# A graph network's sort and edge stage: b2 added in place in PSUM, sorted slots in three reused regions with adjacent rows, and a fourth buffer for rows read back and turned

## The chip, the cores and the metric

One core of one Trainium2 chip runs the program. The time is device microseconds of one execution. The engines are TensorE (PE, with its weight loads as PEld), VectorE (DVE), ScalarE (ACT), GpSimd (POOL) and SyncE (SP, which only issues DMAs).

## What is computed

Six message-passing layers over 5000 nodes and 165000 edges sorted by destination, 100 attributes an edge, 128 features a node; then a residual and a layer norm:

```python
for l in range(6):
    W = ssp(edge_attr @ mlp_w1[l] + mlp_b1[l]) @ mlp_w2[l] + mlp_b2[l]   # ssp(x) = softplus(x) - log 2
    W = W * C[:, None]                    # C: cosine cutoff of the edge's length
    xf = h @ conv_w1[l]
    msg = xf[src] * W
    agg = segment_sum(msg, dst, 5000)
    h = h + (ssp(agg @ conv_w2[l] + conv_b2[l]) @ lin_w[l] + lin_b[l])
out = layernorm(x + h)
```

## The kernel before

**Units.** Edges go in units of 512 (4 tiles of 128). There are 323 units: 14 windows of 23 and a rest of one. In a window the first 10 units are sorted by source block (125 nodes) before the layers begin, into 10 sorted units and one spill unit of at most 3 tiles of edges that found no room. The other units stay as they are ("near" units). A layer has 337 steps: 140 sorted, 14 spill and 183 near ones.

**The sort.** The list `prep_order` is an order written out by hand, which each engine walks through. For every window DVE ranks the edges (`rank` to `rank_slots`, with cumulative counts from small matmuls in p_near) and gives each a slot number, slot_no. For every unit ("rec") ACT loads attributes (L822), PE transposes them (L1431), ACT joins them with four meta values (LO, REL, CUT, SRC) to records of 104 floats (L841, L843), and POOL scatters them row by row to slot_rows in DRAM, one indirect DMA a tile (L778). slot_rows has rows for every window; SP clears a window's rows from a tile of zeros (L580, 4 stores of 572 KB), for window w+1 during window w, so that unused slots have cutoff 0. After a window's scatters have landed, its 11 units are read back ("post"): SP loads 512 rows (L602), each partition getting 4 rows that lie 128 rows apart; PE transposes them (L1439); ACT copies row LO (L850) and the turned record (L851); DVE makes one-hot columns times cutoff (`hots`, L1143) and the source picks (L1153). SP stores the one-hots (L607), the attributes (L612) and the picks (L616). Buffers: 3 of `back`, 3 of `turned`, 3 of `hots_new`. ACT may fill `turned` again when the store of three units ago has landed (attr_out). All SP issues are on one queue, in order: back(q), then hots_store(q-2), then store(q-3). DVE also makes the near units' one-hots (L1162, L1168), and a first projection of the nodes runs beside.

**The layers.** A step u on PE: lin(u+2) into p_lin (L1457), edge_w(u), the second product, into p_w (L1466), scatter(u-1), the sum of messages by one-hots into p_near (L1491) or p_win (L1502), and for sorted units pick_x(u), the gather of xf by a product with one-hot picks into p_xg (L1476). ACT does three activations on p_lin (L873 to L877). DVE: the softplus sum of u+1 (L1202), bias_w(u), p_w + b2 into w_edge in SBUF (L1193), message(u), w_edge times xg or p_xg (L1217), and the addition of p_near to agg_t for u-1 (L1229). For near and spill units xg comes by indirect DMAs of POOL, one a tile, 774 a layer (L795), with 8 buffers; POOL begins a layer's gathers when all of the former layer's xf is stored. p_w, w_edge and msg have two buffers each. edge_w(u) waits for bias_w(u-2) and for the softplus of u. Node work is spread over the steps behind the last edge of each group of 500 nodes.

## Time and profile before

| what | us |
|---|---|
| median of 3 runs | 7259.71 (7258.52 to 7260.85) |
| profiled execution | 7271.28 |
| its span | 7269.4 |
| busy: PE, DVE, ACT, POOL | 6367.2, 5102.8, 4347.5, 5157.6 |

A "share" of DMA is the mean busy share of the core's 16 DMA engines. The clock is TensorE's granted one, 1.00 being 2.4 GHz. An idle time stands with what ended it. An SP issue shown as long is one in which SP could not go on.

### The profile page before, as it was taken

The page shows a single profiled execution, that of the slowest core. Times are in us where ns is not written, and L with a number is a line of the kernel's source. Part 1 is how long each engine was busy: PE and PEld are TensorE (multiplying, and loading weights), DVE is VectorE, ACT ScalarE, POOL GpSimd, SP SyncE. Part 2 cuts the span into 40 slices and gives each one's busy share as a digit, 9 for nine tenths or more (in the row PEclk, how much of TensorE's full clock was granted, in tenths as well). Part 3 has the DMA queues.
Part 4 walks back from the last instruction along what each step waited for, and adds up shares of the span by engine and source line. Part 5 has one row for each costly group of instructions (what it writes and reads, how often), then busy time and mean ns, then how long its engine had stood idle before and what let it go on. Part 6 is the DMA issues. An engine that isn't in the chain of part 4 may idle for free. (4 is left out here: it accounts for less than half of the span.)

```text
span 7269.4 us, 212313 instructions
## 1 busy us (share of the span) xinstructions
PE 6367.2 (88%) x74697; PEld 4966.3 (68%) x74697; DVE 5102.8 (70%) x9045; ACT 4347.5 (60%) x7015; POOL 5157.6 (71%) x5220
## 2 busy tenths in 40 slices
PE   2433349999999999989999899999899999899997
PEld 1222227777777777777777677777677777677775
DVE  7665646777767777767777677777677777677776
ACT  1222226666666666656666666666566666566665
POOL 5555637777767777767777677777677777677774
PEclk7555559999999999999999999999999999999998
DMA  6888877777767777767777676777677776677765
GB/s 187 244 241 248 251 218 213 212 210 213 213 187 208 211 210 212 213 181 210 213 212 213 184 208 204 213 213 211 179 213 210 211 212 206 188 213 211 213 211 183
DMA packets 1062383, 1526.85 MB, mean 210 GB/s; under 512 B 253657, under 2 KB 617629, under 8 KB 1061013
## 3 DMA queue, kind: packets, MB, share of 16 engines
q1 hardware_dynamic: 844054, 1131.96, 50.2%
q0 software_dynamic: 166528, 334.50, 17.8%
q10 hardware_dynamic: 50750, 46.60, 2.1%
q8 instruction: 633, 10.37, 0.6%
q14 instruction: 418, 3.42, 0.1%
HBM read 1299.55 MB, written 215.52 MB: 208 GB/s over the span
## 5 line engine op out<-in xcount | busy, mean ns | idle before, releaser
L795 POOL DMA_INDIRECT xg<-xf_rows,src_all x4392 | 4308.5, 981 | 1553.6 <-issue 1383.0
L1466 PEld LDWEIGHTS p_w<-w_sb,ssp 128*128 128x128 f32 x16008 | 2117.2, 192 | 960.6 <-issue 840.5
L1457 PE MATMUL p_lin<-attr_sb,w_sb 101*128 101x512 f32 (+1 forms) x4048 | 2152.9, 613 | 72.7 <-DVE ssp L1202 27.9
L873 ACT ACTIVATE x_act<-p_lin 128x512 f32<-128x512 f32 (+1 forms) x2024 | 1197.4, 592 | 1668.7 <-PE p_lin L1457 1649.0
L1466 PE MATMUL p_w<-w_sb,ssp 128*128 128x128 f32 x16008 | 2125.5, 275 | 0.0
L1193 DVE TENSOR_TENSOR w_edge<-p_w,b_all 128x512 f32<-128x512 f32 (+1 forms) x2022 | 1379.3, 682 | 590.8 <-PE p_w L1466 519.3
L877 ACT ACTIVATE x_act<-x_act,half_col 128x512 f32<-128x512 f32 (+1 forms) x2024 | 1452.3, 718 | 71.1 <-issue 5.4
L1202 DVE SCALAR_TENSOR_TENSOR ssp<-p_lin,x_act 128x512 f32<-128x512 f32 (+1 forms) x2023 | 1375.2, 680 | 24.4 <-ACT x_act L877 14.8
L875 ACT ACTIVATE x_act<-x_act 128x512 f32<-128x512 f32 (+1 forms) x2024 | 1267.6, 626 | 64.1
L1502 PE MATMUL p_win<-slot_hot,msg 128*128 128x168 f32 x7224 | 1186.5, 307 | 8.9 <-DMA slot_hot<-slot_hots 4.9
L1502 PEld LDWEIGHTS p_win<-slot_hot,msg 128*128 128x128 f32 x7224 | 1049.3, 191 | 10.1 <-DMA slot_hot<-slot_hots 5.1
L1217 DVE TENSOR_TENSOR msg<-w_edge,xg 128x512 f32<-128x512 f32 (+1 forms) x1182 | 809.4, 685 | 266.6 <-DVE w_edge L1193 127.9
L778 POOL DMA_INDIRECT slot_rows<-rec,slot_no x560 | 586.7, 1048 | 409.3 <-ACT rec L843 250.4
L1217 DVE TENSOR_TENSOR msg<-w_edge,p_xg 128x512 f32<-128x512 f32 x840 | 577.4, 687 | 309.0 <-PE p_xg L1476 290.9
L1457 PEld LDWEIGHTS p_lin<-attr_sb,w_sb 101*128 101x128 f32 x4048 | 645.8, 192 | 166.5 <-issue 89.9
L1476 PE MATMUL p_xg<-xf_parts,pick 125*128 125x128 bf16 x10080 | 712.1, 221 | 3.3 <-DVE xf_parts L1268 3.0
L1476 PEld LDWEIGHTS p_xg<-xf_parts,pick 125*128 125x128 bf16 x10080 | 575.5, 98 | 39.5 <-issue 3.6
L1491 PE MATMUL p_near<-onehot,msg 128*32 128x32 f32 x35136 | 504.8, 199 | 69.4 <-DVE agg_t L1229 52.0
L1491 PEld LDWEIGHTS p_near<-onehot,msg 128*32 128x32 f32 x35136 | 385.7, 112 | 207.2 <-issue 58.7
L1229 DVE TENSOR_TENSOR agg_t<-p_near,agg_t 128x32 f32 x1098 | 210.9, 192 | 336.6 <-issue 330.0
L1143 DVE TENSOR_SCALAR hots_new<-node_no,back 128x168 f32<-128x168 f32 x616 | 193.3, 376 | 292.0 <-DMA back<-slot_rows 286.3
L1439 PE MATMUL p_xg<-ident,back 128*104 128x128 f32 x308 | 82.2, 423 | 308.8 <-DMA back<-slot_rows 308.8
(147 smaller groups left out, 2438.2 us busy)
## 6 DMA issues: line engine op xcount, KB each, us to landing
slot_hot<-slot_hots SPq DMA_DIRECT2D x844, 336.0 KB
attr_sb<-attr_t SPq DMA_DIRECT2D x1101, 200.0 KB
attr_sb<-slot_attr SPq DMA_DIRECT2D x843, 200.0 KB
pick<-slot_pick SPq DMA_DIRECT2D x844, 125.0 KB
onehot<-near_hot SPq DMA_DIRECT2D x1102, 64.0 KB
xg<-xf_rows,src_all POOLq DMA_INDIRECT x4392
slot_hots<-hots_new SPq DMA_DIRECT2D x154, 336.0 KB, 9.0
slot_rows<-zeros SPq DMA_DIRECT2D x56, 572.0 KB, 7.2
```

The lines of the kernel that those rows point to most:

```text
L795: nc.gpsimd.indirect_dma_start(out=xg[g % XG_BUFS][:, t * P:(t + 1) * P], out_offset=None, in_=xf_rows[p], in_offset=bass.IndirectOffsetOn ...
L873: nc.scalar.activation(x, p_lin[s][:, 0:width(u)], ACT.Abs).then_inc(abs_done, 1)
L875: nc.scalar.activation(x, x, ACT.Exp, scale=-1.0).then_inc(exp_done, 1)
L877: nc.scalar.activation(x, x, ACT.Ln, bias=half_col[:, :], scale=0.5).then_inc(ln_done, 1)
L1193: nc.vector.tensor_tensor(w_edge[turn(p, u)][:, 0:width(u)].rearrange("p (t f) -> p t f", f=P), p_w[turn(p, u)][:, 0:width(u)].rearrange(" ...
L1202: nc.vector.scalar_tensor_tensor(out=ssp[s][:, 0:width(u)], in0=p_lin[s][:, 0:width(u)], scalar=0.0, in1=x_act[s][:, 0:width(u)], op0=ALU. ...
L1217: nc.vector.tensor_tensor(msg[turn(p, u)][:, cols], w_edge[turn(p, u)][:, cols], x[:, cols], ALU.mult).then_inc(msg_done, 1)
L1457: nc.tensor.matmul(p_lin[s][:, 0:width(u)], w1[w], attr_sb[j][0:lin_rows, 0:width(u)], start=True, stop=True).then_inc(lin_done, 1)
L1466: mm = nc.tensor.matmul(p_w[s][:, cols], ssp[s][:, cols], w2[p], start=True, stop=True)
L1476: mm = nc.tensor.matmul(p_xg[:, t * P:(t + 1) * P], pick[b % G_BUFS][0:BLOCK, t * TILE:(t + 1) * TILE], xf_parts[p][0:BLOCK, steps[u][2] * ...
L1491: mm = nc.tensor.matmul(p_near[f:f + STRIP, 0:NEAR], msg[s][:, t * TILE + f:t * TILE + f + STRIP], onehot[a % HOT_BUFS][:, t, :], start=(t ...
L1502: mm = nc.tensor.matmul(p_win[:, 0:SPAN], msg[s][:, t * TILE:(t + 1) * TILE], slot_hot[j][:, t, :], start=(u == first_of[w] and t == 0), s ...
```

## The change

slot_rows shrinks to three regions, used in turn by windows (w modulo 3) and cleared once, by 33 stores of 208 KB from a part of a `hots_new` buffer. POOL waits, before it scatters window w, until the units of window w-3 have been turned and made into one-hots. As a region then holds old rows, DVE keeps `held`, for each slot whether its window filled it (from the block sums, spread by one more matmul, and the spill count), and multiplies the cutoffs read back by it. Slot numbers are laid out so that a partition's four rows (three in a spill unit) lie next to each other: the read-back takes them as one piece. Spill units are read, turned and stored with three tiles. `back` and `turned` have four buffers. In the layers bias_w of near and spill units writes p_w in place, message reads it there, and edge_w(u) waits for message(u-2) instead of bias_w(u-2). At the very end one semaphore of the norm is replaced by another.

The diff, with context left out:

```diff
@@ -42,13 +42,14 @@
-BACK_BUFS = 3
-TURNED_BUFS = 3
+BACK_BUFS = 4
+TURNED_BUFS = 4
...
-ZERO_PARTS = 4
+ZERO_PARTS = 11
+REGIONS = 3
@@ -158,8 +159,7 @@
-    slots = wins * slot_units * UNIT
-    slot_rows = nc.dram_tensor("slot_rows", [slots, REC], F32, kind="Internal").ap()
+    slot_rows = nc.dram_tensor("slot_rows", [REGIONS * slot_units * UNIT, REC], F32, kind="Internal").ap()
@@ -237,6 +237,10 @@
+            four_no = early("four_no", [P, wt])
+            slot_at = early("slot_at", [P, SPILL_TILES])
+            held = early("held", [P, wins, src_blocks + SPILL_TILES])
+            cut_held = [early(f"cut_held{j}", [P, UNIT_TILES]) for j in range(2)]
@@ -262,7 +266,7 @@
-            zeros = early("zeros", [P, slot_units * UNIT_TILES * REC // ZERO_PARTS])
+            zeros = hots_new[-1][:, :, :].rearrange("p t c -> p (t c)")[:, 0:slot_units * UNIT_TILES * REC // ZERO_PARTS]
@@ -316,7 +320,7 @@
-        slots_zeroed = [sem(f"slots_zeroed{i}") for i in range(2)]
+        slots_zeroed = [sem(f"slots_zeroed{i}") for i in range(REGIONS)]
@@ -519,8 +522,8 @@
-                if i == 2 and w + 1 < wins:
-                    prep_order.append(("zero", w + 1))
+                if w == 0 and i % 3 == 1 and i // 3 + 1 < REGIONS:
+                    prep_order.append(("zero", i // 3 + 1))
@@ -552,6 +555,8 @@
+        held_at = slice(2 * src_blocks, 3 * src_blocks)
+
@@ -573,12 +578,10 @@
-                if w >= 2:
-                    sp.wait_ge(slots_zeroed[w % 2], 16 * ZERO_PARTS * (w // 2))
...
-                    sp.dma_start(rows[part * some:(part + 1) * some, :].rearrange("(p r) c -> p (r c)", p=P), zeros[:, :]
-                                 ).then_inc(slots_zeroed[w % 2], 16)
+                    sp.dma_start(rows[part * some:(part + 1) * some, :].rearrange("(p r) c -> p (r c)", p=P), zeros
+                                 ).then_inc(slots_zeroed[w], 16)
@@ -599,17 +602,19 @@
                         sp.wait_ge(hots_made, n - BACK_BUFS + 1)
-                    sp.dma_start(back[n % BACK_BUFS][:, :, :],
-                                 slot_rows[n * UNIT:(n + 1) * UNIT, :].rearrange("(t p) c -> p t c", p=P)
+                    first = (w % REGIONS * slot_units + i) * UNIT
+                    sp.dma_start(back[n % BACK_BUFS][:, 0:tiles_in(i), :].rearrange("p t c -> p (t c)"),
+                                 slot_rows[first:first + tiles_in(i) * TILE, :].rearrange("(p t) c -> p (t c)", t=tiles_in(i))
...
                     sp.wait_ge(hots_made, n + 1)
-                    sp.dma_start(slot_hots[n], hots_new[n % HOTS_BUFS][:, :, :].rearrange("p t c -> p (t c)")
+                    some = tiles_in(slot_list[n][1])
+                    sp.dma_start(slot_hots[n, :, 0:some * SPAN], hots_new[n % HOTS_BUFS][:, 0:some, :].rearrange("p t c -> p (t c)")
...
                     sp.wait_ge(turned_copied, n + 1)
-                    sp.dma_start(slot_attr[n], turned[n % TURNED_BUFS][META:REC, :]).then_inc(attr_out[n % TURNED_BUFS], 16)
+                    sp.dma_start(slot_attr[n, :, 0:tiles_in(i) * TILE], turned[n % TURNED_BUFS][META:REC, 0:tiles_in(i) * TILE]).then_inc(attr_out[n % TURNED_BUFS], 16)
@@ -766,11 +771,15 @@
             pool.wait_ge(ones_ready, ATTR_BUFS)
-            nc.gpsimd.memset(zeros[:, :], 0.0).then_inc(zeros_ready, 1)
+            nc.gpsimd.memset(zeros, 0.0).then_inc(zeros_ready, 1)
...
                 if i == 0:
-                    wait_alone(pool, "pool", slots_zeroed[w % 2], 16 * ZERO_PARTS * (w // 2 + 1))
+                    if w < REGIONS:
+                        wait_alone(pool, "pool", slots_zeroed[w], 16 * ZERO_PARTS)
+                    else:
+                        wait_alone(pool, "pool", back_turned, (w - REGIONS + 1) * slot_units)
+                        wait_alone(pool, "pool", hots_made, (w - REGIONS + 1) * slot_units)
@@ -847,8 +856,9 @@
-                    nc.scalar.copy(lo_row[n % TURNED_BUFS][:, :], p_back[n % 2][LO:LO + 1, :])
-                    nc.scalar.copy(turned[n % TURNED_BUFS][0:REC, :], p_back[n % 2][0:REC, :]).then_inc(turned_copied, 1)
+                    cols = slice(0, tiles_in(slot_list[n][1]) * TILE)
+                    nc.scalar.copy(lo_row[n % TURNED_BUFS][:, cols], p_back[n % 2][LO:LO + 1, cols])
+                    nc.scalar.copy(turned[n % TURNED_BUFS][0:REC, cols], p_back[n % 2][0:REC, cols]).then_inc(turned_copied, 1)
@@ -967,6 +977,8 @@
+            for t in range(SPILL_TILES):
+                stepped(nc.vector.tensor_scalar(slot_at[:, t:t + 1], row_no[:, :], float(SPILL_TILES), float(t), ALU.mult, ALU.add))
@@ -1023,6 +1035,7 @@
+                stepped(nc.vector.tensor_reduce(four_no[:, :], at_least[:, :, UNIT_TILES:src_blocks:UNIT_TILES], AX.X, ALU.add))
@@ -1033,6 +1046,7 @@
+                stepped(nc.vector.tensor_scalar(held[:, w, 0:src_blocks], p_near[:, held_at], row_no[:, :], None, ALU.is_gt))
@@ -1050,9 +1064,14 @@
-                    out=slot_f[:, :], in0=block_no[:, :], scalar=float(TILE), in1=rank_of[:, :], op0=ALU.mult, op1=ALU.add))
+                    out=slot_f[:, :], in0=rank_of[:, :], scalar=float(UNIT_TILES), in1=block_no[:, :], op0=ALU.mult, op1=ALU.add))
+                stepped(nc.vector.scalar_tensor_tensor(
+                    out=slot_f[:, :], in0=four_no[:, :], scalar=float(UNIT - UNIT_TILES), in1=slot_f[:, :],
+                    op0=ALU.mult, op1=ALU.add))
...
+                stepped(nc.vector.tensor_scalar(held[:, w, src_blocks:], slot_at[:, :], p_near[:, src_blocks + 1:src_blocks + 2],
+                                                None, ALU.is_lt))
@@ -1062,7 +1081,7 @@
-                    out=slot_no[:, w, :], in0=slot_f[:, :], scalar=float(w * slot_units * UNIT), in1=slot_d[:, :],
+                    out=slot_no[:, w, :], in0=slot_f[:, :], scalar=float(w % REGIONS * slot_units * UNIT), in1=slot_d[:, :],
@@ -1137,13 +1156,20 @@
                     dve.wait_ge(back_loaded[j], 16 * (n // BACK_BUFS + 1))
+
+                    c = cut_held[n % 2]
+                    some, at = tiles_in(i), i * UNIT_TILES
+                    stepped(nc.vector.tensor_tensor(c[:, 0:some], back[j][:, 0:some, CUT], held[:, w, at:at + some], ALU.mult))
...
                         dve.wait_ge(hots_out[k], 16 * (n // HOTS_BUFS))
-                    for t in range(UNIT_TILES):
+                    if n == HOTS_BUFS - 1:
+                        for zeroed in slots_zeroed:
+                            dve.wait_ge(zeroed, 16 * ZERO_PARTS)
+                    for t in range(some):
                         last = nc.vector.tensor_scalar(hots_new[k][:, t, :], node_no[:, :], back[j][:, t, REL:REL + 1],
-                                                       back[j][:, t, CUT:CUT + 1], ALU.is_equal, ALU.mult)
+                                                       c[:, t:t + 1], ALU.is_equal, ALU.mult)
                     if i >= SORTED:
-                        last = nc.vector.tensor_copy(spill_src[:, w * SPILL + i - SORTED, :], back[j][:, :, SRC])
+                        last = nc.vector.tensor_copy(spill_src[:, w * SPILL + i - SORTED, 0:some], back[j][:, 0:some, SRC])
@@ -1182,17 +1208,22 @@
                     dve.wait_ge(stored_j, 16 * len(those[j::len(stored)]))
-            for j in range(2):
-                dve.wait_ge(slots_zeroed[j], 16 * ZERO_PARTS * (wins // 2))
+            for zeroed in slots_zeroed:
+                dve.wait_ge(zeroed, 16 * ZERO_PARTS)
             nc.vector.tensor_reduce(far_flag[:, :], far_parts[:, :], AX.X, ALU.max).then_inc(flag_ready, 1)
+
+
+            def weights_of(s, u):
+                return w_edge[s] if is_sorted(u) else p_w[s]
...
                     dve.wait_ge(w_done, done(m, p, u))
+                    s = turn(p, u)
                     nc.vector.tensor_tensor(
-                        w_edge[turn(p, u)][:, 0:width(u)].rearrange("p (t f) -> p t f", f=P),
-                        p_w[turn(p, u)][:, 0:width(u)].rearrange("p (t f) -> p t f", f=P),
+                        weights_of(s, u)[:, 0:width(u)].rearrange("p (t f) -> p t f", f=P),
+                        p_w[s][:, 0:width(u)].rearrange("p (t f) -> p t f", f=P),
@@ -1213,9 +1244,9 @@
                         x = xg[g % XG_BUFS]
-                    cols = slice(0, width(u))
-                    nc.vector.tensor_tensor(msg[turn(p, u)][:, cols], w_edge[turn(p, u)][:, cols], x[:, cols], ALU.mult
-                                            ).then_inc(msg_done, 1)
+                    s = turn(p, u)
+                    nc.vector.tensor_tensor(msg[s][:, 0:width(u)], weights_of(s, u)[:, 0:width(u)], x[:, 0:width(u)],
+                                            ALU.mult).then_inc(msg_done, 1)
@@ -1392,7 +1422,8 @@
-                nc.tensor.matmul(p_near[:, 0:src_blocks], below[:, :], block_sum_b[:, :], start=True, stop=True
+                nc.tensor.matmul(p_near[:, 0:src_blocks], below[:, :], block_sum_b[:, :], start=True, stop=True)
+                nc.tensor.matmul(p_near[:, held_at], ones_b[:, :], block_sum_b[:, :], start=True, stop=True
@@ -1435,7 +1466,7 @@
-                    for t in range(UNIT_TILES):
+                    for t in range(tiles_in(slot_list[n][1])):
@@ -1459,7 +1490,7 @@
-                    pe.wait_ge(w_biased, freed(m, p, u, 2))
+                    pe.wait_ge(msg_done, freed(m, p, u, 2))
```

## Rows read from the trace of the kernel before

**Rows 1.** The page's slices of the span, in tenths.

```profile
PE   2433349999999999989999899999899999899997
DMA  6888877777767777767777676777677776677765
```

**Rows 2.** Windows, sort: busy (count) of PE, PEld, DVE, ACT, POOL; clock, DMA, GB/s.

```profile
54.00:115.00 61.00, 13.84 (x72) 11.15 (x72) 46.61 (x63) 9.92 (x29) 47.70 (x42) 0.70 0.44 145
115.00:1064.00 949.00, 369.49 (x1355) 222.87 (x1355) 584.20 (x1195) 237.44 (x585) 539.00 (x519) 0.50 0.82 243
1005.00:1064.00 59.00, 21.59 (x65) 10.85 (x64) 25.32 (x66) 14.54 (x28) 0.00 (x0) 0.50 0.78 216
```

**Rows 3.** SP's queue in order of time, in the sort: start us, duration us.

```profile
604.34 6.61 SPq L580 DMA_DIRECT2D slot_rows<-zeros  x4
611.05 1.27 SPq L602 DMA_DIRECT2D back<-slot_rows  x1
...
1031.89 0.38 SPq L602 DMA_DIRECT2D back<-slot_rows  x1
```

**Rows 4.** DMA view of 115:1064: queue's packets, MB, share; issues, KB each, landing.

```profile
q1 hardware_dynamic: 167369, 175.21, 62.0%
...
back<-slot_rows SPq DMA_DIRECT2D x154, 208.0 KB, 9.3
slot_rows<-zeros SPq DMA_DIRECT2D x44, 572.0 KB, 7.0
```

**Rows 5.** GpSimd's groups, whole trace: count, busy us, mean ns, idle before.

```profile
L795 POOL DMA_INDIRECT xg<-xf_rows,src_all x4392 | 4308.5, 981 | 1553.6 <-issue 1383.0 <-DMA xf_rows<-xf_now 141.6 <-DVE msg L1217 29.0
L778 POOL DMA_INDIRECT slot_rows<-rec,slot_no x560 | 586.7, 1048 | 409.3 <-ACT rec L843 250.4 <-issue 158.9
L795 POOL DMA_INDIRECT xg<-xf_rows,spill_src x252 | 254.9, 1012 | 76.8 <-issue 76.8
```

**Rows 6.** Timeline, the first scatter of a record.

```profile
54.74 1.42 POOL L778 DMA_INDIRECT slot_rows<-rec,slot_no  x1 [46.47 <-ACT rec L843]
```

**Rows 7.** Windows from a layer's first gathered message to its last, the first and fourth layer.

```profile
1090.00:2088.00 998.00, 981.66 (x12135) 779.87 (x12133) 728.41 (x1258) 675.21 (x1053) 752.31 (x766) 1.00 0.71 211
...
4158.00:5163.00 1005.00, 983.12 (x12108) 779.49 (x12108) 727.27 (x1255) 671.38 (x1047) 757.17 (x769) 0.99 0.70 207
```

**Rows 8.** Waits in 4480:4520: us in total, times, longest.

```profile
DVE msg L1217 <- DMA xg<-xf_rows,src_all: 4.0, 4, 3.3
```

**Rows 9.** The window 4480:4520.

```profile
4480.00:4520.00 40.00, 36.81 (x445) 28.80 (x444) 25.50 (x45) 24.38 (x38) 30.49 (x32) 0.91 0.65 196
```

**Rows 10.** DMA view of 1300:2070, SP's queue in the layers.

```profile
q1 hardware_dynamic: 82698, 120.47, 49.7%
```

**Rows 11.** Waits in 100:1000, the longest.

```profile
ACT lo_row L850 <- DMA slot_attr<-turned: 607.1, 124, 14.1
```

**Rows 12.** The page's groups of VectorE in the layers: count, busy, mean ns, idle before.

```profile
L1193 DVE TENSOR_TENSOR w_edge<-p_w,b_all 128x512 f32<-128x512 f32 (+1 forms) x2022 | 1379.3, 682 | 590.8 <-PE p_w L1466 519.3
...
L1202 DVE SCALAR_TENSOR_TENSOR ssp<-p_lin,x_act 128x512 f32<-128x512 f32 (+1 forms) x2023 | 1375.2, 680 | 24.4 <-ACT x_act L877 14.8
...
L1217 DVE TENSOR_TENSOR msg<-w_edge,xg 128x512 f32<-128x512 f32 (+1 forms) x1182 | 809.4, 685 | 266.6 <-DVE w_edge L1193 127.9
...
L1217 DVE TENSOR_TENSOR msg<-w_edge,p_xg 128x512 f32<-128x512 f32 x840 | 577.4, 687 | 309.0 <-PE p_xg L1476 290.9
...
L1229 DVE TENSOR_TENSOR agg_t<-p_near,agg_t 128x32 f32 x1098 | 210.9, 192 | 336.6 <-issue 330.0
```

**Rows 13.** VectorE's groups in 54:1080, the reduce that the new one is like.

```profile
L1025 DVE TENSOR_REDUCE block_no<-at_least 128x40 f32<-128x1560 bf16 x13 | 23.0, 1771 | 0.0
```

**Rows 14.** Timeline of a layer's start: start, duration, what, idle before.

```profile
2119.34 0.69 DVE L1217 TENSOR_TENSOR msg<-w_edge,xg 128x512 f32<-128x512 f32 x1 [0.19 <-DVE w_edge L1193]
2119.39 1.45 POOL L795 DMA_INDIRECT xg<-xf_rows,src_all  x1 [0.30 <-issue]
...
2121.15 0.94 POOL L795 DMA_INDIRECT xg<-xf_rows,src_all  x1 [0.31 <-issue]
```

## What the change should do

> **What bounds the kernel now.** I read the page's slices first, then the windows, SP's queue, and for the layers POOL against PE. They show two stages: a short one in which TensorE (PE) is mostly idle while the DMA engines are at eight tenths, and a long flat one in which PE is full [rows 1]. The windows put the sort between 0 and about 1079 us and the six layers behind it.
>
> In the sort, the stretch 115:1064, where records are read back, has DMA at 0.82, PE at 39%, VectorE (DVE) at 62% and POOL at 57% [rows 2]. SP's own timeline shows issues back to back, and each issue takes 1.3 us or more, four zero stores 6.6 us [rows 3]. The same read-back issue takes 0.38 us in a lull near the end [rows 3], so otherwise the full queue holds SP back. SP's queue alone fills 62.0% of sixteen engines [rows 4]. In 1005:1064 POOL has nothing left to do and DMA is still at 0.78 [rows 2]. So the sort is set by what SP's queue has to move. POOL is the next candidate: its 560 scatters take 586.7 us with 158.9 us between them, 746 us, and it waits 250.4 us for ACT's records [rows 5]. It begins at 54.7 us [rows 6].
>
> In the layers there are two candidates. POOL never stops: 4308.5 + 254.9 us of gathers, 1459.8 us between them (the start's idle time in it) and almost no wait for a free buffer, 29.0 us [rows 5]. For six layers that is about 1000 us each. PE is busy 981.7 of the 998 us from the first gathered message of the first layer to its last, at full clock [rows 7]. Which of them sets the pace is told by who waits. The first layer's stretch has no message that waits for a gather, and it takes 998 us; the others take 995 to 1005 us [rows 7]. So PE sets the pace and POOL runs one or two units ahead of it. The exception is instructive: in 4480:4520 messages wait 4.0 us for gathers [rows 8]; PE is busy 36.8 of these 40 us and the granted clock is 0.91 [rows 9], so part of them ran at 1.2 GHz after PE had idled. That layer is the one of 1005 us.
>
> **The zero stores.** Before, every one of 14 windows has its own stretch of slot_rows, cleared by 4 stores of 572 KB. Now there are three regions, cleared once by 33 stores of 208 KB. To price it I need the cost of a packet and of a byte on one queue. SP's queue in the sort: 0.620 x 949 us x 16 engines = 9414 engine-us for 167369 packets and 175.21 MB [rows 4]. In the layers (1300:2070): 0.497 x 770 x 16 = 6123 engine-us for 82698 packets and 120.47 MB [rows 10]. Two equations give 10.8 ns a packet and 43.4 ns a kilobyte (an estimate from these two rows). In 115:1064 there are 44 stores [rows 4] of 128 packets of 4576 B: 5632 x 0.209 us = 1179 engine-us, 74 us of all sixteen engines. The 22 new stores of regions 1 and 2 are issued before unit 5 of the first window. They cost 2816 x 0.083 us / 16 = 15 us of engines in 54:115, where DMA is at 0.44 [rows 2], so they hide; were that cover gone they would cost those 15 us. The mask that replaces the clearing comes below.
>
> **Rows read back.** Each of 154 reads took 512 packets of 416 B; now it takes 128 of 1664 B (1248 B in a spill unit). By the same two prices: 78848 x 28.9 ns = 2279 engine-us before, about 1604 after, 42 us of sixteen engines. No row shows a 1664 B packet alone, so the bounds are nothing, if only bytes count, and 42 us. I take 42, because the prices come from rows that hold just this mix. Below nothing is excluded, since the bytes fall and no packet is added. Storing three of four tiles in 14 spill units drops 14 x 84 KB = 1.2 MB of slot_hots and some slot_attr, 5 us of engines.
>
> **The sum for the sort.** 74 + 42 + 5 = 121 us of engines. 949 x 0.818 = 776 us of work stand in the stretch; 655 remain. At an unchanged share of 0.82 that takes 801 us, 148 us less. But POOL now comes close. From 115 to 1005 us it had 539 us of scatters and some 150 us between them, 77% of 890; in 135 us less that is 91%. Two nearly full resources disturb each other, so I take a share of 0.80: 655 / 0.80 = 819 us, a gain of **130 us**. For the bounds I take the two shares that the rows show at the edges of such stretches: 0.74, below the tail's 0.78, gives 885 us (gain 64), and 0.86, above the 0.82, gives 762 us (gain 187). POOL's floor is lower: 54.7 + 746 + a last window of reads of about 59 us = 860 us, against 1064 - 130 = 934.
>
> The fourth buffer for reads changes nothing by itself: SP's earlier wait for the third last one-hot store already holds it back. The fourth for turned rows lets ACT wait for the fourth last attribute store rather than the third last; ACT waits 607 us for these [rows 11], but the ring in front of that store is full, so it changes who waits and not what is moved. I give it 5 us, between 0 and what a fuller SP queue could return. Sort: **-135 us**.
>
> **Work added in the sort.** Per window DVE gets a reduce of 360 elements (between the 192 ns of a 32-element sum [rows 12] and the 1771 ns of a 1560-element reduce [rows 13]; near 0.6 us by their slope), three operations of 3 to 40 elements at about 0.19 us, and PE one small matmul. Per read-back DVE gets one product of 4 elements, at most 0.19 us. That is 14 x 1.2 + 154 x 0.19 = 46 us, beside 584 us of 949 [rows 2]; 630 of 814 us is 77%, so it hides; without that cover 46 us. Only the first window's share, with the three set-up operations, about 1.5 us, lies on the path to the first scatter. POOL's new waits at a window (rows of the window three before turned and read) stand ahead of its scatters alone, and ACT has made window w's first record after its copies for w-3, so they are met. DVE's one wait for all zeroing stands at the third read-back, when the last zero store has long been issued; rank work behind it isn't held. Nothing for both.
>
> **The layers.** b2 is added in place in PSUM for the 197 units of a layer with gathered rows; the message then reads PSUM and xg instead of two SBUF tiles. PE's wait of edge_w(u) for the message of u-2 instead of its bias is free: scatter(u-2), one turn earlier on PE, has already waited for it. The timeline shows what is won: a gather that starts 0.05 us into msg<-w_edge,xg takes 1.45 us where the next but one takes 0.94 [rows 14]. The mean is 981 ns [rows 5], so about 0.04 us x 774 = 30 us of POOL in a layer. PE is the bound, so only the waits for gathers go: against the first layer's 998 us the other five lose 3, 0, 7, 0 and -3 us, 7 in all (the first layer's and the 1005 us one are shown [rows 7]); DVE's waits for gathers in the whole trace are about 89 us, some 33 of them the first unit of a layer, which stays. Bounds 0 and 50 us, I take **-12**.
>
> The Trainium skill says (SBUF — State Buffer, two separate sides) that VectorE and GpSimd lock one port pair against each other while a VectorE instruction has two SBUF inputs. The 1.45 us row agrees. The same skill (VectorE: DVE Perf Modes, TRN2 errata) charges 120 cycles rather than 58 for a PSUM source, 65 ns more a message. The products with and without a PSUM source take 687 and 685 ns [rows 12], so the trace does not bear it out; by the page DVE would get 77 us more over 1182 messages, hidden.
>
> No row shows DVE writing PSUM. Nearest are the same add into SBUF, 682 ns, and the softplus sum and products, 680 to 687 ns [rows 12]. I take no change. As bounds I let the add and the product together move by 0.69 us either way, one such operation; that is hidden, since a near unit costs DVE 0.68 x 2 + 0.19 of gap [rows 14] + 0.685 + 0.19 + 0.30 of issue before the sum [rows 12] = 2.73 us, a sorted one 2.24, with 197 and 140 of them in a layer 2.53 on average, against 998 / 337 = 2.96 us of PE.
>
> **The sum.** Profiled execution 7271.3 us (span 7269.4): -135 - 12 + 1.5 = 7125.8. It lies 11.6 us above the runs' median, so the forecast is 7114, I say **7113 us**.
>
> **Rivals.** (A) In the sort the chain POOL - ACT - DMA landing comes first and the freed engine time stays idle: gain 64 us or less, down to some 20; then 7190 to 7235. For it: POOL at 91%. Against: it waits for ACT, which waits for stores. (B) POOL is the bound of the layers. Then 30 us x 6 = 180 us go in place of the 12: 6945. The skill's port page gives this result if nothing else limits. Against it: PE 98% busy and the first layer's stretch. (C) DVE writes PSUM slower. It decides from a rise of (2.96 - 2.53) / 0.585 = 0.74 us a gathered unit, as DVE then passes PE. At a rise of 1.1 us it costs 0.36 x 1182 = 426 us, less 135: about 7550, slower than before; up to a rise of 0.85 us the sort still pays for it. (D) The clearing was hidden and the sort stays: about 7250, no change.
>
> **Chances.** Forecast 0.75, A 0.12, B 0.04, C 0.04, D 0.05. Forecast's own range is 7040 to 7190; it holds most of what lies between the bounds 7022 and 7196, and A's edge touches it. A measurement tells about 0.2% (15 us) from no change. Faster: forecast, A and B, 0.91; same: D, 0.05; slower: C, 0.04.
>
> **What would show it.** Right: first gather of the layers near 945 us instead of 1079; SP still back to back; DMA near 0.8 in the sort; each gather 0.94 us; layers of 1020 to 1025 us. Wrong: SP idle and POOL without waits in the sort (A); layers near 995 us (B); adds of well over 1 us (C).

## The result

| | median us | range, runs | ratio to before [95%] |
|---|---|---|---|
| before | 7260.28 | 7258.52 to 7262.55, 4 | |
| after | 7141.80 | 7131.69 to 7144.56, 4 | 0.9834 [0.9817, 0.9851] |

The profiled execution of the kernel after took 7144.56 us, its span 7142.4. The forecast was 7113 us in 7040 to 7190. The sum of the steps came close, but its two halves did not. The first gather of the layers splits a trace into the sort (all before it) and the layers (from it to the end of the span):

| us | before | after | difference | forecast |
|---|---|---|---|---|
| first gather (sort) | 1079.3 | 1004.7 | -74.6 | -135 + 1.5 |
| from there to the end (layers) | 6190.1 | 6137.7 | -52.4 | -12 |

In this pair of traces the sort gave a little over half of what was expected of it and the layers four times as much. The experiments below look for both causes. Single traces say nothing on small differences. Four traces of the changed sort (after, after_again, e1, e7) have their first gather between 991.0 and 1005.4 us, two of the old one (before, e6) at 1079.3 and 1068.4. The layers took 6137.7 to 6150.5 us in the ten traces that add b2 in place in PSUM and 6190.0 to 6191.5 in the three with all four gathers that add it in SBUF (before, e1, e11). The 52.4 us of the table is therefore the top of a range that begins at 40.

### The profile page after: what moved, and what is told of

It is laid out like the page before. It is cut to its first block and busy times, and to the rows that moved or that the text cites. A ratio compares the mean times of both kernels' runs of the same rounds, so it can differ in the third digit from the quotient of the medians.

```text
span 7142.4 us, 212533 instructions
## 1 busy us (share of the span) xinstructions
PE 6353.3 (89%) x74697; PEld 4957.2 (69%) x74697; DVE 5148.2 (72%) x9244; ACT 4356.0 (61%) x7015; POOL 4993.5 (70%) x5220
## 5 line engine op out<-in xcount | busy, mean ns | idle before, releaser
L804 POOL DMA_INDIRECT xg<-xf_rows,src_all x4392 | 4154.1, 946 | 1646.0 <-issue 1337.8
L1224 DVE TENSOR_TENSOR p_w<-p_w,b_all 128x512 f32<-128x512 f32 (+1 forms) x1182 | 814.1, 689 | 297.1 <-PE p_w L1497 227.8
L1248 DVE TENSOR_TENSOR msg<-p_w,xg 128x512 f32<-128x512 f32 (+1 forms) x1182 | 806.6, 682 | 214.6 <-DVE p_w L1224 136.8
L787 POOL DMA_INDIRECT slot_rows<-rec,slot_no x560 | 594.0, 1061 | 333.7 <-ACT rec L852 178.5
L1248 DVE TENSOR_TENSOR msg<-w_edge,p_xg 128x512 f32<-128x512 f32 x840 | 577.7, 688 | 308.5 <-PE p_xg L1507 283.6
L1224 DVE TENSOR_TENSOR w_edge<-p_w,b_all 128x512 f32<-128x512 f32 x840 | 576.2, 686 | 285.4 <-PE p_w L1497 284.8
L1260 DVE TENSOR_TENSOR agg_t<-p_near,agg_t 128x32 f32 x1098 | 210.9, 192 | 336.7 <-issue 332.0
L1470 PE MATMUL p_xg<-ident,back 128*104 128x128 f32 x301 | 80.3, 421 | 271.9 <-DMA back<-slot_rows 271.7
```

The source lines that it names most:

```text
L804: nc.gpsimd.indirect_dma_start(out=xg[g % XG_BUFS][:, t * P:(t + 1) * P], out_offset=None, in_=xf_rows[p], in_offset=bass.IndirectOffsetOn ...
L1224: nc.vector.tensor_tensor(weights_of(s, u)[:, 0:width(u)].rearrange("p (t f) -> p t f", f=P), p_w[s][:, 0:width(u)].rearrange("p (t f) -> ...
L1248: nc.vector.tensor_tensor(msg[s][:, 0:width(u)], weights_of(s, u)[:, 0:width(u)], x[:, 0:width(u)], ALU.mult).then_inc(msg_done, 1)
```

## The profile after

Windows, sort, columns as in [rows 2]:

```profile
54.00:115.00 61.00, 14.84 (x74) 11.96 (x74) 50.95 (x77) 9.98 (x29) 45.66 (x40) 1.00 0.33 101
115.00:990.00 875.00, 365.40 (x1353) 219.14 (x1353) 617.55 (x1381) 245.57 (x587) 548.32 (x521) 0.52 0.77 231
```

The first gather, from POOL's timeline:

```profile
1004.70 0.98 POOL L804 DMA_INDIRECT xg<-xf_rows,src_all  x1 [69.39 <-issue]
```

The DMA view of 115:990, against [rows 4], with SP's queue (q1), POOL's (q0) and ACT's (q10):

```profile
DMA packets 136197, 202.40 MB, mean 231 GB/s; under 512 B 17269, under 2 KB 83832, under 8 KB 136088
q1 hardware_dynamic: 101767, 146.65, 54.6%
q0 software_dynamic: 16705, 27.83, 13.4%
q10 hardware_dynamic: 17680, 27.45, 9.3%
```

SP's queue moved 28.6 MB and 65602 packets less than in [rows 4]. Work in the stretch, as share times length: 0.818 x 949 = 776 us of a mean engine before, 0.773 x 875 = 676 after. So the transfers did become cheaper by 100 us (121 forecast), but the time fell by 75 only and the share fell with it, from 0.82 to 0.77. DVE's added work is in 617.55 us of 875, 71%. One thing did get worse: SP's own waits for what other engines had yet to finish (one-hots, turned rows, landed scatters) add up to 160 us of these 875, against 108 of the 949 before. The largest entry of each, before and after:

```profile
SPq L607 <- DVE hots_new L1143: 29.8, 25, 4.4
SPq L612 <- DVE hots_new L1169: 48.8, 32, 5.6
```

SP's timeline at the place of [rows 3] (start, duration, and the long entry is time in which SP could not go on):

```profile
603.62 1.67 SPq L606 DMA_DIRECT2D back<-slot_rows  x1
605.33 2.79 SPq L612 DMA_DIRECT2D slot_hots<-hots_new  x1
608.16 0.57 SPq L617 DMA_DIRECT2D slot_attr<-turned  x1
608.78 0.94 SPq L621 DMA_DIRECT2D slot_pick<-pick_new  x1
609.82 0.76 SPq L606 DMA_DIRECT2D back<-slot_rows  x1
```

SP is back to back here. In this unit attributes and picks go in 0.6 to 0.9 us, in the next in 1.2 and 1.3. POOL by lines (count, busy and mean ns, idle before and its releaser), against [rows 5]:

```profile
L804 POOL DMA_INDIRECT xg<-xf_rows,src_all x4392 | 4154.1, 946 | 1646.0 <-issue 1337.8
L787 POOL DMA_INDIRECT slot_rows<-rec,slot_no x560 | 594.0, 1061 | 333.7 <-ACT rec L852 178.5
```

Gathers fell from 981 to 946 ns each. The waits of the layers (engine and line that waits, for what, us in all, times, the longest) show who used this. Before, from 1075 us on:

```profile
DVE w_edge L1193 <- PE p_w L1466: 519.3, 809, 8.7
DVE msg L1217 <- DMA xg<-xf_rows,src_all: 75.2, 60, 6.2
PE p_near L1491 <- DVE agg_t L1229: 52.0, 43, 4.0
POOL xg L795 <- DVE msg L1217: 29.0, 95, 0.3
```

After, from 1000 us on:

```profile
DVE w_edge L1224 <- PE p_w L1497: 284.8, 394, 6.5
DVE p_w L1224 <- PE p_w L1497: 227.8, 430, 1.9
POOL xg L804 <- DMA xf_rows<-xf_now: 230.0, 5, 47.2
POOL xg L804 <- DVE msg L1248: 80.0, 232, 3.0
DVE msg L1248 <- DMA xg<-xf_rows,src_all: 27.7, 21, 5.6
```

Messages wait for gathers 28 us rather than 75, and PE waits 20 us rather than 52 for the addition of a sum (L1229, now L1260). Instead POOL waits: 80 us for a free xg, 230 us for the next layer's xf (141.6 before). It finishes a layer early. PE in two stretches of layers, windows with columns as above, against [rows 7]:

```profile
1300.00:2000.00 700.00, 697.14 (x8627) 553.29 (x8626) 519.59 (x896) 480.60 (x750) 508.38 (x538) 1.00 0.72 211
2034.00:3023.00 989.00, 977.87 (x12108) 776.41 (x12108) 728.16 (x1256) 671.44 (x1047) 727.82 (x769) 1.00 0.72 210
```

And DVE's operations in question (L1224 adds b2, in place and into SBUF; L1248 is the message):

```profile
L1224 DVE TENSOR_TENSOR p_w<-p_w,b_all 128x512 f32<-128x512 f32 (+1 forms) x1182 | 814.1, 689 | 297.1 <-PE p_w L1497 227.8
L1248 DVE TENSOR_TENSOR msg<-p_w,xg 128x512 f32<-128x512 f32 (+1 forms) x1182 | 806.6, 682 | 214.6 <-DVE p_w L1224 136.8
L1224 DVE TENSOR_TENSOR w_edge<-p_w,b_all 128x512 f32<-128x512 f32 x840 | 576.2, 686 | 285.4 <-PE p_w L1497 284.8
```

Writing PSUM costs 689 ns against 686 for SBUF, so rival C had no ground.

## The experiments

Ratios are to the kernel before, run on the same chip beside each; its median differed between chips (7260.8 to 7270.9 us).

### Parts of the change undone: e1 to e4

Before the kernel 7270.92 us (7 runs) on this chip. **e1**, b2 into SBUF again:

```diff
-                return w_edge[s] if is_sorted(u) else p_w[s]
+                return w_edge[s]
...
-                    pe.wait_ge(msg_done, freed(m, p, u, 2))
+                    pe.wait_ge(w_biased, freed(m, p, u, 2))
```

> The changed kernel with b2 added into w_edge in SBUF again for every unit, and edge_w waiting for the bias of two units ago. Theory: the 52 us that the layers lost (from the first gather to the end 6190 us before, 6138 after) came from GpSimd's gathers, which two-SBUF-input products stretch, and from the PE stalls behind late gathers. Then gathers are back near 0.98 us, the layers take about 6190 us and the time is near 7194 us. Rival: the layers gained by something else (the end of the sort, where the data lie); then the time stays at 7142 us within 8 us though the gathers are longer.

Measured: 7191.15 us, 0.9891 [0.9868, 0.9914]; gathers 981 ns, layers 6191.5 us.

```profile
L804 POOL DMA_INDIRECT xg<-xf_rows,src_all x4392 | 4309.4, 981 | 1551.2 <-issue 1375.4
```

With this one edit the gathers' 981 ns and the layers' 6190 us of the kernel before are back. So the whole gain in the layers, 40 to 52 us by the traces, is the in-place addition (with the wait of edge_w that goes with it).

**e2**, three buffers:

```diff
-BACK_BUFS = 4
-TURNED_BUFS = 4
+BACK_BUFS = 3
+TURNED_BUFS = 3
```

> The changed kernel with three buffers for rows read back and turned. Theory of the full queue: the buffers only change who waits; 7137 to 7150 us. Rival, the round trip (the lightened sort is held by the time from issuing a read to the store that needs it): each buffer less shortens what can be in flight, ACT waits again for the third last attribute store, and the sort takes 10 to 30 us more; 7152 to 7172 us.

Measured: 7158.45 us, 0.9844 [0.9822, 0.9866], first gather 1009.2. The buffers give some 5 us at most, within what one sort differs by. The absolute time lies in the rival's range, but the ranges were set on a chip where before took 7260 us, and it took 7271 here; by the ratio, 0.9844 beside 0.9834 and 0.9841 for the whole change, nothing is lost that the runs could show.

**e3**, a partition's rows 128 apart again, in the slot numbers and in the read-back:

```diff
-                    sp.dma_start(back[n % BACK_BUFS][:, 0:tiles_in(i), :].rearrange("p t c -> p (t c)"),
-                                 slot_rows[...].rearrange("(p t) c -> p (t c)", t=tiles_in(i))
+                    sp.dma_start(back[n % BACK_BUFS][:, 0:tiles_in(i), :],
+                                 slot_rows[...].rearrange("(t p) c -> p t c", p=P)
```

> The changed kernel with the slot numbers of before, so that a partition's four rows lie 128 rows apart and are read as packets of 416 B (regions and mask kept, the same number of operations). Theory of the full queue: 42 us of sixteen engines come back, at a share of 0.77 that is 54 us; near 7196 us. Rival, the round trip: the engines have idle time for it and only the landing of a read gets longer; under 20 us more, 7142 to 7162 us.

Measured: 7164.05 us, 0.9845 [0.9821, 0.987], first gather 1018.2. A single trace puts the adjacent rows at 14 us of the sort, which is no more than the sorts differ by. The work of a mean engine came back by 31 us (shares of the queues times length: 0.798 x 888 = 709 in 115:1003, against 678 in 115:990 after), not by 42, and most of it cost no time. The 7196 us of the full queue did not come.

**e4**, 13 times four stores of 572 KB to rows that nothing reads, at the places of the old clearing:

```diff
+                if i == 2 and w + 1 < wins:
+                    prep_order.append(("scratch", w + 1))
...
+                for part in range(4):
+                    sp.dma_start(scratch_rows[...], flat).then_inc(slots_zeroed[0], 16)
```

> The changed kernel with four stores of 572 KB a window put back on SP's queue, at the place where the old zero stores stood, into rows that nobody reads (from a table already in SBUF). Theory of the full queue: 13 x 4 x 128 packets of 4576 B at 0.209 us are 87 us of sixteen engines, at a share of 0.80 about 105 us; near 7247 us. Rival, the round trip: part of it fits into idle engine time, under 55 us more; below 7197 us.

Measured: 7211.2 us, 0.9919 [0.9895, 0.9942], first gather 1052.3, between the two expectations. The same 115:990 as above, and the stretch up to 15 us before the first gather, as in the other kernels:

```profile
115.00:990.00 875.00, 347.45 (x1295) 210.59 (x1295) 593.89 (x1309) 231.88 (x561) 550.36 (x520) 0.50 0.80 248
115.00:1037.00 922.00, 365.83 (x1350) 219.81 (x1351) 617.18 (x1377) 244.27 (x584) 550.36 (x520) 0.50 0.80 247
```

52 stores at the prices of the prediction are 52 x 128 x 0.209 / 16 = 87 us of a mean engine. 8 of the 52 are issued before 115 us, where there was room; in 115:1037 the work of a mean engine is 0.80 x 922 = 738 us, 60 more than after. The sort became 48 us longer (against 1004.7; 61 against the 991 of e1), and the mean share rose from 0.77 to 0.80, so a part of the added transfers ran where engines had been idle. At a mean of 0.77 the sort isn't simply full, nor is it free.

### Which wait holds the sort: e5, and the layers from the other side: e6, e7

The kernel after once more, as the ground for this chip (before: 7266.31 us, 9 runs):

> The changed kernel itself, as the mark for the other kernels on this chip. The runs so far differ by some 10 us from chip to chip in the kernel before as well, so its ratio to the kernel before is wanted beside the others: 0.983 to 0.985.

Measured: 7151.88 us, 0.9841 [0.9828, 0.9854], first gather 1005.4, layers 6141.5.

A rival for the lost gain was the round trip: the page of after shows PE waiting for the rows read back (PE p_xg<-ident,back, 271.7 us), and SP asks for them only one unit ahead of their use. **e5** lets every step behind the read-back come one unit later:

```diff
-while post_at < len(posts) + 3 and (
+while post_at < len(posts) + 4 and (
...
-for what, q in (("back", post_at), ("post", post_at - 1), ("hots", post_at - 1), ("pick", post_at - 2),
-                ("hots_store", post_at - 2), ("store", post_at - 3)):
+for what, q in (("back", post_at), ("post", post_at - 2), ("hots", post_at - 2), ("pick", post_at - 3),
+                ("hots_store", post_at - 3), ("store", post_at - 4)):
```

> The changed kernel with a read-back issued two units ahead of its transposition instead of one (all later steps of the sort's unit one place further back, buffers unchanged at four). Theory of the round trip: ACT and PE, which work in order, wait for a read that was issued one unit of 5.7 us earlier and lands after about 9 us, and POOL's records queue behind that; with two units of lead the wait goes and the sort loses 30 to 60 us; 7085 to 7115 us beside 7142 of the changed kernel. Theory of the full queue: nothing changes, within 8 us.

Measured: 7138.48 us, 0.9822 [0.9808, 0.9835], first gather 1005.5. The reads come a unit earlier, and in the trace the sort stays where it was: ACT waits for the stores of turned rows instead (414 us in 115:900). But this trace is of the slowest of the five runs (7155 us; the others took 7133 to 7144), and the median is 13 us below the changed kernel's, with intervals that just overlap. So the lead may have given some 10 us, more than the 8 allowed for a full queue. The 30 to 60 us of the round trip did not come: it isn't what holds most of the sort.

**e6**, the kernel before with the in-place addition alone (`weights_of`, and edge_w's wait, as in the change):

> The kernel before with the addition of b2 in PSUM alone (for units with gathered rows; edge_w waits for the message of two units ago). Theory: the layers lose 40 to 52 us, the sort stays; ratio to before 0.993 to 0.9945. Rival: the layers gain only together with the new sort; ratio 0.998 to 1.

Measured: 7213.79 us, 0.993 [0.9913, 0.9948]; layers 6143.7, gathers 946 ns:

```profile
L795 POOL DMA_INDIRECT xg<-xf_rows,src_all x4392 | 4153.0, 946 | 1656.1 <-issue 1338.1
```

The edit alone takes 46 us off the layers in this trace (52.5 between the medians), whichever sort stands ahead of it. e1 and e6 together show this from both sides.

**e7**, how much the gathers cost at all. b2 goes into SBUF as in e1, and POOL gathers three of four tiles of a unit, the fourth being filled once with ones, so that part of the messages isn't computed:

```diff
-                            for t in range(tiles_at(u)):
+                            for t in range(3):
```

> The changed kernel with b2 added into SBUF as before and only three of the four gathers of a near unit (the fourth tile of xg holds ones, so those messages are wrong). It takes the gathers' count away and leaves the stretching of a single gather. Theory: GpSimd's pace matters only through messages that wait for rows; with three quarters of the gathers none waits, and the layers take 6138 us as with the sum in PSUM, within 10 us. Rival: the product that reads PSUM is itself what helps VectorE and PE; then the layers stay near 6190 us. If GpSimd alone were the bound of the layers, they would now be near 6 x 750 us plus the ends and PE would have to show below 98% before.

Measured: 7122.39 us, 0.9802 [0.9779, 0.9825], layers 6118.3.

```profile
L807 POOL DMA_INDIRECT xg<-xf_rows,src_all x3294 | 3172.9, 963 | 2379.1 <-DVE msg L1251 1301.7
```

POOL now idles 1302 us for want of a free xg, so it holds nothing up, and the layers take 6118.3, 20 us less than expected of the theory. That is near what PE and DVE need by themselves (a quarter of the gathers' transfers is gone as well, which this run can't tell apart). In the kernel before the gathers thus cost up to 6190.1 - 6118.3 = 72 us, 12 us a layer, and the change takes back 40 to 52 of them.

### Few engines or all: e8 to e11

The theory left for the sort is that transfers aren't spread evenly. The source picks are stored as 125 rows, the attributes as 100, everything else as 128. If a store of 125 rows goes to few of the sixteen engines, these are full while the mean is 0.77. **e8** computes and stores 128 rows of picks, 2.4% more bytes:

```diff
-slot_pick = nc.dram_tensor("slot_pick", [wins * slot_units, BLOCK, UNIT], BF16, kind="Internal").ap()
+slot_pick = nc.dram_tensor("slot_pick", [wins * slot_units, P, UNIT], BF16, kind="Internal").ap()
...
-sp.dma_start(slot_pick[n], pick_new[b % PICK_BUFS][0:BLOCK, :])
+sp.dma_start(slot_pick[n], pick_new[b % PICK_BUFS][:, :])
```

> The changed kernel with the source picks made, and stored in the sort, as 128 rows instead of 125 (the three more rows are zero and nobody reads them). It moves 2.4% more bytes of picks. Theory of the few engines: a DMA of 125 rows is carried by 5 of the 16 engines (16 has no common factor with 125, 5 has) and one of 100 rows by 10, so some engines are full though the mean share is 0.77. The picks' packets of 1024 B are about 840 engine-us, 168 us on each of five engines, and would be 54 us on each of sixteen; the sort then loses 50 to 90 us and the time is 7055 to 7095 us, ratio to before 0.972 to 0.977. Theory of the mean share (all engines alike): nothing gained, 7142 to 7150 us, ratio near 0.984.

Measured (before 7260.8 us here, 9 runs): **7025.19 us**, 7022.08 to 7032.29, 0.9673 [0.9655, 0.9691]; first gather 879.6. Window of e8:

```profile
115.00:865.00 750.00, 351.54 (x1348) 206.74 (x1348) 610.99 (x1375) 244.58 (x584) 555.59 (x520) 0.51 0.85 269
```

Its POOL line of scatters:

```profile
L787 POOL DMA_INDIRECT slot_rows<-rec,slot_no x560 | 602.0, 1075 | 219.0 <-issue 156.6
```

Three more rows a store make the sort 125 us shorter, far more than the 50 to 90 expected. The mean share goes from 0.77 to 0.85. In POOL's row the wait for ACT's records, 178.5 us in after, no longer comes first: 62.1 us are left of it.

The pages of the two profiles hold a hint to how many engines a store runs on. After, then e8:

```profile
DMA packets 999936, 1498.42 MB, mean 210 GB/s; under 512 B 174440, under 2 KB 565540, under 8 KB 998564
DMA packets 1001896, 1498.86 MB, mean 213 GB/s; under 512 B 175980, under 2 KB 567500, under 8 KB 1000524
```

e8 has 1960 packets more, 14 for each of 140 stores. Three are the added rows of 1024 B. The other eleven are under 512 B (1540 in all), and in the trace's packet records they are of 4 B. If each engine that takes a part of a store ends it with one such packet, 125 rows went to 5 engines and 128 go to 16. The times of the packets of 1024 B agree: after never has more than 7 of them under way at once, and more than 5 only for 0.1% of the time in which there are any; e8 has up to 16.

**e9** stores the attributes as 112 rows as well (**e10** also splits the attributes' loads into 96 and 4 rows):

```diff
-slot_attr ... [wins * slot_units, attrs, UNIT]
+slot_attr ... [wins * slot_units, 112, UNIT]
...
-turned[n % TURNED_BUFS][META:REC, ...]
+turned[n % TURNED_BUFS][META:META + 112, ...]
```

> As the kernel with picks of 128 rows, and the turned attributes are stored as 112 rows instead of 100 (the further rows go to rows that nobody reads), 12% more bytes. Theory of the few engines: 100 rows go on 10 engines, 112 on 16; some 1670 engine-us on ten engines become 1870 on sixteen, 167 to 117 us each; 10 to 40 us less than the kernel with picks alone, where GpSimd's 746 us of scatters do not yet end last. Theory of the mean share: 5 to 15 us more.

> As the kernel before in this list, and ACT loads the sort's attributes as 96 rows and 4 rows in two DMAs instead of 100 rows in one. Theory of the few engines: 1170 engine-us leave ten engines for sixteen, 117 to 73 us each, and the further issue costs ACT 0.3 us a unit; 0 to 25 us less, since the scatters' own pace (54.7 + 746 us and the last window's reads) is near. Theory of the mean share: no change or a few us more for the issues.

Measured: e9 **7018.61 us**, 0.9664 [0.9646, 0.9681], first gather 872.8; e10 7021.36, 0.9665 [0.9646, 0.9684], first gather 871.9. Neither differs from e8 by more than the intervals; the 10 to 40 us expected of e9 did not come. The packets were spread all the same: e9 has 2772 more than e8, 18 for each of 154 stores (12 rows and 6 small ones, as from 10 engines to 16), and e10 1400 more than e9 on ACT's queue, 10 for each of 140 loads. But in e9 POOL spends 603.6 us in scatters and 158.3 between them, of the 774 us from its first to its last, so nothing that relieves the DMA engines can give much any more. e9 has the lowest time here, 1.7% less than the change and 3.4% less than before.

**e11** puts the edit of e8 alone into the kernel before:

> The kernel before with one edit: the source picks of a sorted unit are computed and stored as 128 rows instead of 125 (the same edit as the one that took the sort of the kernel after from a first gather at 1005 us to 880). Theory of few engines: a store of 125 rows loads few of the sixteen engines, so those are full, and evenly spread work such as the zero stores lies partly beside them. With the picks spread the mean share can rise, but before has 776 us of work a mean engine in 115:1064, 100 more than after, and at the 0.84 of the kernel with spread picks this alone needs 924 us: first gather between 1035 and 1060, the median near 7233 us (ratio 0.995 to 0.998), and the whole change is then worth 155 to 180 us in the sort rather than 75. Rival: the two savings are independent of each other (the picks' store cost SP's queue a fixed time each); then the first gather comes near 1079 - 126 = 953 us and the median near 7135 (ratio 0.983), and the change is worth 75 us either way.

Measured (before 7265.45 us here, 7 runs): 7104.45 us, 7102.16 to 7108.59, 0.9778 [0.9758, 0.9797]; first gather 912.9. Window of e11, up to 15 us before its first gather, and its SP queue there:

```profile
115.00:898.00 783.00, 355.37 (x1350) 211.54 (x1350) 581.38 (x1189) 236.74 (x581) 540.62 (x518) 0.54 0.92 293
q1 hardware_dynamic: 167849, 174.07, 69.9%
```

Its POOL line of scatters:

```profile
L778 POOL DMA_INDIRECT slot_rows<-rec,slot_no x560 | 588.2, 1050 | 267.9 <-issue 159.2
```

SP's queue has 1960 packets more than before in the whole trace, again 14 for each of 140 stores. Both expectations missed, on the same side: 913 us is shorter than the 1035 to 1060 of the theory and than the 953 of the rival. The direction stands more firmly than before, since one edit that adds bytes takes 166 us off the kernel before and lifts the mean share from 0.82 to 0.92. My number was wrong for two reasons. I took e8's 0.84 (0.85 in the window above) as the most that the engines reach; but in e8 POOL had become the bound (602.0 + 156.6 us of the 772 from 56 to 829 us) and the engines were waiting for it. And I took the 776 us of work as fixed: SP's queue has as many packets here as in [rows 4] (167849 and 167369), but the work of a mean engine is 0.919 x 783 = 720 us, 56 less, so each packet took less time when they were spread. With the picks spread the whole change is worth 913 - 880 = 33 us of the sort rather than 75: then POOL takes over, not the engines.

## Why the prediction was right, and where it was not

- **What bounds the kernel.** Right for the layers as a whole (PE, 98.9% busy in the second stretch above) and half right for the sort. What SP's queue moves did set most of the sort, as said: e4, e8 and e11, which added transfers to it or spread them, moved the first gather by 48, 125 and 166 us, and e5, which moved only waits, by nothing that its trace shows. What the view could not tell is *how much room* 0.82 leaves. I took the share for the state of all sixteen engines; e11 reaches 0.92 with the same packets.
- **Work removed from the queue**, forecast 121 us of a mean engine, measured 100. The price of the read-back was too high: the trace's packet records give 128 us of a mean engine for the reads before and 100 after, and e3 31 us, where 42 were forecast. The zero stores took 72 us (74 forecast). Besides, the time of a packet isn't fixed, as e11 shows, so part of any such difference is not work taken away.
- **From work to time: this step failed.** The prediction divided the work left by a nearly unchanged mean share (0.82, lowered to 0.80 for POOL), so that 121 us off the mean became 130 off the end. The measured share fell to 0.77, and 100 us off the mean became 75. (The 0.74 and 0.86 of its bounds stand in no row, though 0.77 lies between them.)
- **What the share hid** is unevenness: the picks' 125 rows sat on few engines, by e8, e11 and the packets counted there, and in the kernel before more rows a store were worth more than the whole change. When some engines are full and others not, a microsecond of evenly spread work taken away can give one microsecond at most, and never 1/0.8. An estimate from the packet records: put the picks' time on five engines, that of the attributes' stores and loads on ten that include those five (that they are the same ones is an assumption), and the rest on all sixteen. The fullest engines then have 995 us of work for the 949 of before, 891 for the 875 of after, 811 for the 783 of e11 and 730 for the 750 of e8. The estimate runs a few per cent high, but it has them full in the first three and not in e8. The Trainium skill (DMA: Bandwidth & Descriptors, How many engines (k)) gives a rule: a transfer is split over the largest number of engines up to 16 that divides the slowest dimension of both its sides, here the rows. By it 125 rows go to 5 engines, 100 to 10, 112 and 128 to 16, and the packet counts of e8 to e11 agree; what this is worth in time only e8 and e11 show, since POOL is the bound in e9 and e10. Why the 100 us gave 75, and not 100, stays open. A lead is that SP waited 160 us for other engines in the stretch, 108 before; e4, which added 60 us in its stretch and became 48 longer, shows the same ratio from the other side.
- **Buffers**, 5 us forecast, at most that in e2.
- **Added work hides**: right. The first scatter came at 57.4 us rather than 54.7, 2.7 us for the 1.5 forecast; in the other traces of the changed start it came at 55.8 to 56.7.
- **Layers: right mechanism, wrong size.** The gather went to 946 ns (0.94 us forecast) and PE stayed the bound, but the term of 12 us measured 40 to 52. It was sized against the first layer's 998 us as a floor, because no message waits for a gather there. That it isn't one shows from first gather to first gather: before, the first layer takes 1026.4 us and the next four 1021.9 to 1028.6; after, the first takes 1022.6 and the next four 1013.0 to 1015.2, well under it. The first layer, without waits for gathers, lost 3.8 us, the others 7 to 14 each. e7 shows that without POOL's limit a layer costs 12 us less than before. The waits for gathers that I counted, about 89 us in all with 33 of them excepted, are the visible part. What hangs on them, idle PE behind each, a lower clock after some (0.91 in [rows 9]), and late last messages of a layer, is argued and not measured one by one. (In [rows 14] the gather of 0.94 us is the next one after the 1.45, not the next but one.) The upper bound of 50 us was near the truth.
- **The rivals.** A (the chain POOL, ACT, landing comes first) would have left engines idle for a gain of at most 64 us. Its sign came, a falling share, and 75 us is not far from it. But as the main cause it didn't hold: e8 kept the chain as it is and gained 125 us, and e5 loosened its other end, the reads, and gained 13 us at most. B (POOL bound in the layers) would be 6945; its mechanism was at work for 40 to 52 of its 180 us, as a part-time bound. C and D are excluded, by the 689 ns and by the result.
- **The range** held and the signs did not: the first gather came at 1004.7 us where 945 was to show that the prediction is right. The range held because the two errors, +59 us in the sort and -40 us in the layers, have opposite signs; that leaves 19 us against the profiled executions (7125.8 forecast, 7144.56 measured), and the profiled execution lay 3 us above the median this time, not 12. The nearness of the sum is luck more than method.

## What to carry to other kernels

A mean DMA share of 0.8 doesn't say that the engines are full; before work is taken from such a queue, look at the row counts of its transfers and try the odd ones (125 here) with some rows more: in the kernel before this one edit was worth more (166 us) than the whole change (75 us in the same stage). The count of small packets on the page (under 512 B) is a hint to how many engines a store ran on. Where two engines run at nearly the same pace, don't size a gain from the waits of a "clean" stretch; slow the second one down or relieve it in an experiment (here three of four gathers) and read the room that it really had. And if a limit is removed, ask what the next is: the picks' 128 rows brought POOL's scatters forward as the bound, and with it the value of the change in the sort fell to 33 us.

## What the runs showed of the hardware

- A store of 128 rows in place of 125, 2.4% more bytes, made the stage 125 us (after) and 166 us (before) shorter for 140 such stores: 0.9 to 1.2 us a store. In the kernel with the change the landing of a one-hot store of 336 KB went from 8.4 to 5.5 us with it.
- Each store of 128 rows leaves 14 packets more than one of 125 (1960 for 140 stores): 3 rows and 11 of 4 B, and up to 16 of its row packets are under way at once instead of 7. From 100 to 112 rows it is 18 more (2772 for 154 stores), 6 of them small.
- The same packets took less of the engines' time once they were spread: 720 us of a mean engine in e11 against 776 before, with 167849 and 167369 packets on SP's queue.
- VectorE's addition of 512 columns with source and destination in the same PSUM tile takes 689 ns, into SBUF 686, with a product from SBUF and PSUM 682.
- The indirect gather takes 946 ns rather than 981 when VectorE's message reads one of its two inputs from PSUM (e6 against before; e1 undoes it and has 981 again). The Trainium skill (SBUF — State Buffer, two separate sides) has a lock that fits: a VectorE instruction with two SBUF inputs and a GpSimd operation that reads SBUF exclude each other. The trace agrees in sign; the page gives no size for such a gather, and that this lock is the cause is not shown by a run. The mean loses 35 ns, a single gather in [rows 14] 0.5 us.
